# A fused two-layer graph kernel: how a row of s reaches the partitions for the pair turns

### What is the reference?

```python
# x: 8192 x 64 f32, adj: 8192 x 8192 int32 of 0 and 1
h = relu(layernorm(x))
x = x + (adj == 1) @ h + h
h = relu(layernorm(x))
wh = h @ weight_w
e = leaky_relu((wh @ a_src)[:, None] + (wh @ a_dst)[None, :], 0.01)
attention = softmax(where(adj > 0, e, -1e9), axis=1)
out = x + attention @ wh + bias
```

### What was edited?

The two transfers of 128 KB that SP issued at the head of each pair turn, with the two waits ahead of them, are gone. ACT issues one transfer of 256 KB in its own queue instead, at step r = 4 of the pair turn before, right after it has stored a row of s; the one for the first pair turn comes ahead of that loop. One is loaded beyond the last pair turn and not used; POOL waits for it where it already waited for the stores of the pairs.

```diff
-        def turns(eng, body, between=None):
+        def turns(eng, body, between=None, early=None):
...
             with eng.Fori(1, T0) as turn:
                 body(turn)
+            if early:
+                early()
             with eng.Fori(T0, T0 + NE) as turn:
                 body(turn, [(turn - T0, j) for j in range(2)])
...
                 def body(turn, pairs=()):
-                    if pairs:
-                        sup, j = pairs[0]
-                        sp.wait_ge(s_stored, pairs[-1][0] * 16 + 32)
-                        sp.wait_ge(pair_signs, done(sup * 2 + j))
-                    for n, (sup, j) in enumerate(pairs):
-                        sp.dma_start(pair_s[:, n, :], s_pairs[sup, j].broadcast_to([P, 2 * P])
-                                     ).then_inc(pair_s_in, 16)
                     for m in range(4 * NB):
...
                     if half == 0 and n == 0:
-                        wait_apart(act, pair_s_in, (sup * 2 + j + len(pairs)) * 16)
+                        wait_apart(act, pair_s_in, sup * 16 + 16)
...
+                def load_pair_s(sup):
+
+                    act.wait_ge(s_stored, sup * 16 + 32)
+                    act.wait_ge(pair_signs, done(sup * 2))
+                    act.dma_start(pair_s.rearrange("p n i -> p (n i)"), s_sups[sup].broadcast_to([P, SUPW])
+                                  ).then_inc(pair_s_in, 16)
...
                         pair_steps(pairs, r)
+                        if pairs and r == 4:
+                            load_pair_s(pairs[0][0] + 1)
...
-                turns(act, body)
+                turns(act, body, early=lambda: load_pair_s(0))
...
                 def between():
 
+                    pool.wait_ge(pair_s_in, NE * 16 + 16)
                     for s in pair_stored:
                         pool.wait_ge(s, NE * 16 + 16)
```

More of the change, by code:

```diff
@@ L186, in gnn_two_layers @@
         wh_sups = wh_dram.rearrange("s q (b d) -> s q b d", b=SUP)
-        s_pairs = s_dram.rearrange("a (s j i) -> s j a i", j=2, i=2 * P)
         s_sups = s_dram.rearrange("a (s i) -> s a i", i=SUPW)
```

### Where does the old version spend its time?

How to read it: one execution, slowest core, us unless ns; L and a number is a source line. 1 busy time by engine, 2 the same in 40 slices (tenths; PEclk the granted TensorE clock), 3 DMA queues, 4 the chain that set the end, 5 groups by cost and what they waited for, 6 DMA issues and landing times. The chain is left out here.

```text
span 1455.1 us, 43250 instructions
## 1 busy us (share of the span) xinstructions
PE 1259.9 (87%) x16613; PEld 1215.1 (84%) x16613; DVE 1148.6 (79%) x2248; ACT 858.2 (59%) x1519; POOL 345.7 (24%) x469
## 2 busy tenths in 40 slices
PE   0677788698889889888878799999999998999997
PEld 0677777688879888877767789999999998998997
DVE  7888888888898888888788658888887676666664
ACT  3222222445553544552223888998999999898992
POOL 3224324332441443254324403111100000000000
PEclk9989999899999889999999999999999999999999
DMA  7799999898999999999998011111100000000000
GB/s 251 300 392 400 397 381 375 336 371 311 355 394 353 345 353 382 342 360 381 396 371 312 15 60 38 38 36 51 58 16 16 16 6 13 16 16 17 2 9 10
DMA packets 77458, 301.58 MB, mean 207 GB/s; under 512 B 31265, under 2 KB 39457, under 8 KB 44593
## 3 DMA queue, kind: packets, MB, share of 16 engines
q1 hardware_dynamic: 55456, 287.43, 51.6%
q10 hardware_dynamic: 21904, 12.77, 2.9%
HBM read 287.46 MB, written 12.71 MB: 206 GB/s over the span
## 5 line engine op out<-in xcount | busy, mean ns | idle before, releaser
L361 PE MATMUL psum<-gparts,arena 128*128 128x195 bf16 x7168 | 619.2, 248 | 15.8 <-issue 13.4
L361 PEld LDWEIGHTS psum<-gparts,arena 128*128 128x128 fp8e4 x7168 | 616.6, 98 | 18.2 <-issue 17.2
L310 ACT ACTIVATE arena<-arena,d_col 128x512 int8<-128x512 f32 x896 | 554.2, 709 | 54.7 <-DVE arena L342 51.0
L641 PE MATMUL psum<-arena 128*128 128x192 bf16 x4096 | 408.6, 265 | 27.9 <-DVE arena L459 23.6
L641 PEld LDWEIGHTS psum<-arena 128*128 128x128 fp8e4 x4096 | 375.8, 106 | 37.4 <-issue 29.9
L447 DVE TENSOR_SCALAR arena<-arena 128x2048 fp8e4<-128x2048 int32 x256 | 322.7, 1284 | 72.4 <-DMA arena<-adj 65.4
L627 PEld LDWEIGHTS psum<-pack,arena 128*128 128x128 fp8e4 x4096 | 115.5, 96 | 146.0 <-issue 145.0
L627 PE MATMUL psum<-pack,arena 128*128 128x16 bf16 x4096 | 121.9, 170 | 131.5 <-DVE arena L447 130.7
L772 ACT ACTIVATE arena<-psum 128x512 uint16<-128x512 f32 x128 | 76.0, 594 | 251.4 <-PE psum L627 249.6
L318 DVE TENSOR_SCALAR arena<-words 128x512 uint16 (+1 forms) x448 | 107.4, 312 | 98.0 <-PE psum L361 93.5
L342 DVE TENSOR_TENSOR arena<-arena 128x2048 uint16<-128x2048 uint16 x112 | 138.4, 1236 | 39.6 <-ACT arena L310 33.3
(11 more groups left out here) (107 smaller groups left out, 736.4 us busy)
## 6 DMA issues: line engine op xcount, KB each, us to landing
arena<-adj SPq DMA_DIRECT2D x256, 1024.0 KB, 8.4
partial_sums<-gparts ACTq DMA_DIRECT2D x16, 390.0 KB, 8.7
arena<-partial_sums SPq DMA_DIRECT2D x8, 780.0 KB, 4.7
arena<-s_row SPq DMA_DIRECT2D x16, 256.0 KB, 3.4
arena<-x ACTq DMA_DIRECT2D x16, 128.0 KB, 17.6
x_rows<-arena ACTq DMA_DIRECT2D x16, 128.0 KB, 11.8
wh_rows<-arena ACTq DMA_DIRECT2D x16, 128.0 KB, 11.7
gparts<-s_row SPq DMA_DIRECT2D x16, 128.0 KB, 4.4
```

The costliest lines, as they stand in the source:

```text
L310: last = nc.scalar.activation(sign[:, h % 2, k, :], s_rows[:, par, :], ACT.Sign, bias=d_col[:, t:t + 1])
L361: last = nc.tensor.matmul(psum[:, 4 * par + b, g * 3 * DE:(g + 1) * 3 * DE], m[:, slot, (h % 2) * HC + k, b * P:(b + 1) * P].bitcast(FP8), ...
L641: last = nc.tensor.matmul(psum[:, bank, 0:3 * D], m8[:, t, :], h_parts[:, tt, :, :].rearrange("p c d -> p (c d)"), start=(tt == 0), stop=( ...
```

### What were the times without the change?

| | value |
|---|---|
| median of 3 runs, us | 1453.6 (1451.34 to 1455.35) |
| the profiled execution, us | 1456.85 |
| its span, us | 1455.1 |
| PE, DVE, ACT, POOL busy | 87%, 79%, 59%, 24% |
| transfers of adj in the queue of SP | 256 of 1024 KB, 8.4 us from issue to landing (median) |
| transfers of s for the pair turns, in the queue of SP | 16 of 128 KB, 4.4 us |
| wait of the SP queue at L381 for signs (L820), 250 to 700 us | 27.5 us in 7 waits |
| wait of the SP queue at L386 for clamps (L447), the same stretch | 327.3 us in 142 waits |

### What did the forecast say?

PE, DVE and DMA engines run in lock step, none idle for long (DMA 93%). Terms of 1 to 1.5 us and 1.5 us, beside ACT's issue, gave 1 to 3 us gain, taken as 2: 1451.6 us, range 1444 to 1457.5.

### Did it help?

Change in run time: +0.72%.

| | before | after |
|---|---|---|
| median, us (7 runs each) | 1451.34 (1449.76 to 1455.35) | 1462.13 (1457.47 to 1468.21) |
| ratio, 95% interval | | 1.0072 (1.0043 to 1.0100) |
| the profiled execution, us (span) | 1456.85 (1455.1) | 1468.21 (1466.4) |
| transfers of s for the pair turns | 16 of 128 KB from SP, landing in 4.4 us | 9 of 256 KB from ACT, landing in 5.8 us (4.3 to 17.0) |

The change makes the kernel slower by 0.72%, some 10.5 us. The profiled executions differ by about as much (11.4 us), so their traces can be laid side by side, though both are slower than the medians of their kernels.

The account below looks back on a forecast made before the run.

Parts of the forecast that it names:

- SP's wait at the head of a turn: Head of each pair turn: the wait costs nothing; without the two s transfers adjacency leaves 0.1 to 0.2 us earlier.
- The 256 KB would be taken from the same adjacency transfers: Pair turns: 5.8 us over eight are moved, mostly taken from the same adjacency transfers; a quarter, 1.5 us, kept as gain.
- ACT's issue costs it 0.3 us: ACT in each pair turn: issuing the row costs about 0.3 us, at a place where ACT then waits for PE.
- The row is needed only 27 us later: Pair turn read at about 506 us: the row leaves then and is needed only at 533, 27 us later.
- The way to a slower end: ACT's queue backlog delays x loads and stores while adjacency gets less: 0.8 us in each of eight turns, 1460 us; slower 0.17.
- an upside of earlier adjacency: Pair turns: earlier adjacency may spare PE gaps after which its clock falls, making the gain several times larger.

### Why was the prediction wrong?

I predicted 1451.6 us, with 1444 to 1457.5 us as the range, and 1462.1 us were measured. The prediction took 2 us off 1453.6 us, the median of three runs; seven runs gave 1451.3 us for the kernel before. The main cause of the slowdown is the moment at which the row of s is issued and in flight, in two places. (The row of s is the 256 KB that ACT needs for the signs of a pair turn, one of the eight turns that also do a part of the second layer.) Together they are worth 11.8 us by the means of the runs, against a kernel that has all these transfers on SP. The eight transfers that ACT issues at the end of the fifth of a turn's eight steps cost 7.6 us: with only the first transfer put back to SP the kernel still took 1458.4 us, and with the same eight issued by ACT 5 us earlier it took 1447.7 us (ratios to the kernel before of their own runs 1.0036 and 0.9986). The first transfer, issued 3 us before ACT wants it and landing after 17.0 us, costs 4.9 us: with it alone on ACT and the others on SP the mean was 1455.6 us, with all on SP 1450.8 us.

Point by point:

- **SP's wait at the head of a turn costs nothing, and its end gives 0.1 to 0.2 us a turn, 1 to 1.5 us in all.** The first half is right, the gain did not come. With the two transfers gone from its queue, SP's first adjacency transfer of a turn still leaves 1.4 us after DVE starts the two clamps (the conversions of adjacency to 8 bits, each of which frees a slot), as it did behind them. Without any transfer after the first the kernel took 1452.9 us against 1452.3 us for the kernel before.
- **The 256 KB would be taken from the same adjacency transfers, so the move is nearly free, with a quarter kept as gain.** This is the step that failed, a gain of 1.5 us where the runs show a cost of 7.6 us. They are different transfers, and DVE needs them at different times. A turn has a stretch of some 5 us in which DVE splits masks and takes over the projections and clamps nothing. A row issued at its start delays the two adjacency transfers issued just then: they land in 8.4 to 8.9 us and not in 7.1 to 7.4 us. Nobody waits for that, since DVE is busy elsewhere. A row issued some 5.5 us later lets these two land early, where it helps nobody either, for all four slots (the 1 MB buffers of adjacency) are then in use and no further transfer can be issued until DVE clamps again. Its own bytes then run into the next two, which land in 7.7 us and not in 6.8 to 7.3 us, and for these DVE waits. Over the 8 us where it counts the engines moved 322 GB/s with the eight loads on ACT and 330 GB/s without any, 2.6 MB either way; but ACT's queue moved 0.40 MB of it and not 0.17 MB, and SP's, which carries adjacency, 2.18 MB and not 2.47 MB. Adjacency lost the whole row: 0.26 MB at the 356 GB/s of a turn are 0.7 us, eight times 5.9 us, against 6.2 us measured between these two kernels (twice the standard error 1.9 us). That the two figures meet is not proof that the delay becomes time one for one; what stays open says why. The size stood in the prediction, 5.8 us, as a relief of which a quarter would stay; what was measured is a price of about the whole.
- **ACT's issue costs it 0.3 us where it then waits for PE.** Right in the main: the evacuation behind it starts 0.7 us later (idle of 1.3 us and not 0.6 us), and a run with all transfers on SP and ACT issuing 512 bytes in that place took 1451.7 us against 1450.7 us for the kernel before. That it costs nothing is not shown: against the kernel with the early issue it is 3.6 us more by the means (twice the standard error 2.2 us), so a part of the 7.6 us may be ACT's late issue itself.
- **The row is needed only 27 us later.** True of the seven turns that had a pair turn before them, and not of the first. The prediction read one turn in the middle of the loop and took it for all. The first row is issued between two loops, 3 us before its use; ACT stood for 14.3 us, DVE 5.7 us and PE 5.8 us. That is one wait, once in the kernel, and its 4.9 us are some four tenths of the loss. The prediction had no term for it.
- **The way to a slower end.** The prediction named adjacency that gets less while the row lengthens the backlog in ACT's queue, 0.8 us in each turn, 1460 us. That is close to what the eight transfers do (7.6 us, 0.95 us each), by the adjacency half of it. The other half, loads of x and stores landing later, is not what counts: with the early issue the load of x lands in 17.7 us (median) and with the late one in 16.7 us, and the early one is the faster kernel. The prediction held this way for less likely than no change.

The Trainium skill, "DMA: Bandwidth & Descriptors", section "Queues, rings and completion order", says that each DMA engine goes round between the queues that have work for it, a packet at a time. The runs agree with it as far as they go: a row in ACT's queue delays adjacency in SP's queue (7.7 us to landing against 6.8 us without any row) although they never share a queue. By the same section of the Trainium skill each DMA engine takes up what stands in one queue in the order in which it stands there; in the changed kernel the first row landed at 276.4 us, right behind the load of x issued before it, which landed at 275.1 us.

What stays open is how the late adjacency becomes time. Over 300 to 700 us DVE waits 23.4 us for adjacency with the eight late loads and 19.6 us with all on SP; these 3.8 us are half of the 7.6 us. Over seven pair turns PE is busy 320.4 us with the eight late loads and 311.0 us with all on SP or with none, for the same 4581 matmuls, at a mean granted clock of 0.91 against 0.93 and 0.92, and it does not stand longer. So the loss of these executions shows as PE running longer at the lower clock. Between the changed kernel and the one before it is less plain: over the same turns PE is busy 317.0 and not 314.8 us and stands 3.0 us longer. The prediction had this chain the other way round, as an upside of earlier adjacency; that the late adjacency is what makes PE's slow stretch longer is likely and not shown, since each kernel has one trace. Nor do the runs show that the early issue from ACT beats the kernel before: the interval of its ratio, 0.9969 to 1.0002, holds 1.

### What carries over to other kernels?

In a stream that is nearly saturated, a side transfer can cost about its full time if it is in flight while slots that were just freed are being refilled for a consumer that soon waits (here 0.95 us for each 256 KB), and nothing measurable if it starts where the consumer pauses. Look for that pause in the timeline of the consumer, and choose the moment before the queue: here 5 us within one queue were worth more than the choice between two queues. And when a load is moved into a loop's previous turn, look up the first one by itself: how long before its use it is issued, and what stands ahead of it in its queue.

### What did the runs show of the hardware that was not expected?

- The time to landing differs widely for the same transfer from the same queue: 256 KB from ACT took 4.3 us at best and 17.0 us behind a load of x of 128 KB in rows of 256 bytes, which itself took 23.4 us beside the adjacency stream. From SP, in the midst of that stream, the same 256 KB took 9.2 us, 18 us earlier in the kernel. Whether the place in the queue or the moment made the difference no run separates.
- A busy DMA share says little of what is moved: at shares of 0.93 to 1.02 of the DMA engines' time they moved 313 to 349 GB/s in one kernel and, at 0.99 to 1.10, 408 to 425 GB/s at the same place of the turn in another.
- Over the eight pair turns 2 MB of extra loads, issued at the right moment, cost nothing measurable (1450.5 us with, 1452.9 us without, from one set of runs).
